# Row chunks moved behind the QKV stage, extra dense matmuls and a shared decay product in a retention block

### What is the reference?

```python
h = layer_norm(x, ln1_g, ln1_b)
q, k, v = split(h @ qkv_w + qkv_b, 3)          # 8 heads of 32 channels
h = retention(q, k, v, decay_h, decay_w, 8)
x = x + (h @ proj_w + proj_b) * gamma
h = layer_norm(x, ln2_g, ln2_b)
out = x + gelu(h @ ffn_w1 + ffn_b1) @ ffn_w2 + ffn_b2

def retention(q, k, v, decay_h, decay_w, heads):    # no softmax
    qk_h = einsum('bnhwc,bnHwc->bnhHw', q, k) * decay_h   # along a column
    out_h = einsum('bnhHw,bnHwc->bnhwc', qk_h, v)
    qk_w = einsum('bnhwc,bnhWc->bnhwW', q, k) * decay_w   # along a row
    out_w = einsum('bnhwW,bnhWc->bnhwc', qk_w, v)
    return (out_h + out_w) * 0.5
```

### What does the change do?

Four things are changed together. Row chunks run four slots later in stage A (`ROWS_LAG`), so that chunks 12 to 15 no longer fit and run behind it, ahead of the column chunks; they use the ring of three PSUM pairs as well. The last row chunks are taken in stage C one per slot from its first slot on. TensorE gets matmuls of 128 x 128 by 256 whose result nobody reads: two ahead of the values of each chunk in the middle stretch, and two more after them where the chunk at hand has no help. And for 23 of the 32 column chunks (`HELPED`), head 3 is copied out of PSUM by ScalarE and multiplied by GpSimd, and VectorE's second product takes one head in place of two.

```diff
+    ROWS_LAG = 4
     def rows_slot(i):
-        return -(-CH * (i + 1) // STRIP)
+        return last_strip_of(i) + 1 + ROWS_LAG
     def last_slot(i):
-        return next((s for s in range(STRIPS) if last_chunk_of(min(s + 3, STRIPS - 1)) >= i), None) \
-            if i > last_chunk_of(3) else -1
+        needed = next(s for s in range(STRIPS) if last_chunk_of(min(s + 3, STRIPS - 1)) >= i)
+        return max(min(needed, i - last_chunk_of(3) - 1), -1)
...
+    RING_FIRST = len(A_SCORES)
...
-    COL_CHUNKS = list(range(FIRST_COL, LAST_PASS)) + BEFORE_C
+    HELPED = [i for i in range(FIRST_COL + 2, LAST_PASS) if i >= 2 * CHUNKS or i % 2 == 0]
+    IDLE_WORK = 2
+    BETWEEN = list(range(RING_FIRST, LAST_PASS)) + BEFORE_C
...
         def pair_slot(i, j):
-            return (2 * (i - FIRST_COL) + j) % 3 if FIRST_COL <= i < LAST_PASS else j
+            return (2 * (i - RING_FIRST) + j) % 3 if RING_FIRST <= i < LAST_PASS else j
...
 # GpSimd
-                for i in COL_CHUNKS[:-1]:
-                    add_direction(b, i)
+                for i in BETWEEN:
+                    if i in HELPED:
+                        g, d = combo(i)
+                        pool.wait_ge(raw_taken, helped_no(b, i) + 1)
+                        pool.tensor_tensor(by_line(probs[:, i % 2, HG - 1]), by_line(probs[:, i % 2, HG - 1]),
+                                           decay[:, d, g, HG - 1].unsqueeze(1).broadcast_to([H, LINES, H]),
+                                           ALU.mult).then_inc(helped_done, 1)
+                    if i > RING_FIRST:
+                        add_direction(b, i - 1)
...
 # TensorE
+            def idle_work(b, i):
+                o_free(b, i)
+                for _ in range(IDLE_WORK):
+                    pe.matmul(o_bank(i)[:, 0:C], w_up[:, 0, 0, 0:P], w_up[:, 0, 1, 0:C],
+                              start=True, stop=True, skip_group_check=True)
...
             def values(b, i):
+                o_free(b, i)
...
+                if i in HELPED:
+                    pe.wait_ge(helped_done, helped_no(b, i) + 1)
...
-                values(b, A_VALUES[STRIPS])
-                scores(b, A_SCORES[STRIPS])
-                for i in COL_CHUNKS:
+                for i in BETWEEN:
                     scores(b, i)
-                    values(b, i - 1)
+                    if i > RING_FIRST or PENDING:
+                        idle_work(b, i - 1)
+                        values(b, i - 1)
+                    if i < LAST_PASS and i not in HELPED:
+                        idle_work(b, i)
...
 # ScalarE
-                for i in [CHUNKS - 1] + COL_CHUNKS[:-1]:
-                    store(b, i)
+                for i in BETWEEN:
+                    if i in HELPED:
+                        act.wait_ge(scores_done, chunk_no(b, i) + 1)
+                        act.wait_ge(pv_done, chunk_no(b, i) - 1)
+                        act.activation(probs[:, i % 2, HG - 1], pairs[pair_slot(i, 1)][:, 1, 0:CH],
+                                       ACT.Copy).then_inc(raw_taken, 1)
+                    if i > RING_FIRST:
+                        store(b, i - 1)
...
 # VectorE, products(b, i, j)
-                heads = slice(j * PAIR, (j + 1) * PAIR)
+                n = PAIR - 1 if j and i in HELPED else PAIR
+                heads = slice(j * PAIR, j * PAIR + n)
```

More of the change, by code:

```diff
@@ L64, in build, with last_strip_of @@
     assert N % STRIP == 0 and CHUNKS % 2 == 0 and HD == 32 and STRIPS % 2 == 1
+    def last_strip_of(i):
+        return (CH * (i % CHUNKS + 1) - 1) // STRIP
     def rows_slot(i):
-        return -(-CH * (i + 1) // STRIP)
+        return last_strip_of(i) + 1 + ROWS_LAG
     def last_chunk_of(s):
@@ L74, in last_slot @@
     def last_slot(i):
-        return next((s for s in range(STRIPS) if last_chunk_of(min(s + 3, STRIPS - 1)) >= i), None) \
-            if i > last_chunk_of(3) else -1
+        needed = next(s for s in range(STRIPS) if last_chunk_of(min(s + 3, STRIPS - 1)) >= i)
+        return max(min(needed, i - last_chunk_of(3) - 1), -1)
     A_SCORES = {}
     for i in range(CHUNKS):
-        assert rows_slot(i) not in A_SCORES
-        A_SCORES[rows_slot(i)] = i
+        if rows_slot(i) < STRIPS:
+            assert rows_slot(i) not in A_SCORES
+            A_SCORES[rows_slot(i)] = i
     A_VALUES = {s + 1: i for s, i in A_SCORES.items()}
+    RING_FIRST = len(A_SCORES)
     C_SCORES = {}
@@ L91, in build @@
     C_VALUES[0] = BEFORE_C[-1]
-    COL_CHUNKS = list(range(FIRST_COL, LAST_PASS)) + BEFORE_C
-    assert max(A_SCORES) == STRIPS and max(C_VALUES) < STRIPS
+    HELPED = [i for i in range(FIRST_COL + 2, LAST_PASS) if i >= 2 * CHUNKS or i % 2 == 0]
+    IDLE_WORK = 2
+    BETWEEN = list(range(RING_FIRST, LAST_PASS)) + BEFORE_C
+    PENDING = [RING_FIRST - 1] if STRIPS in A_VALUES else []
+    assert max(C_VALUES) < STRIPS
     with ExitStack() as ctx:
@@ L172, in build @@
         scores_done, probs_done = sem("scores_done"), sem("probs_done")
+        raw_taken, helped_done = sem("raw_taken"), sem("helped_done")
         pv_done, o_taken, o_summed = sem("pv_done"), sem("o_taken"), sem("o_summed")
@@ L228, in o_bank @@
         def o_bank(i):
-            return t_bank if FIRST_COL <= i < LAST_PASS and i % 2 else o_one
+            return t_bank if RING_FIRST <= i < LAST_PASS and i % 2 else o_one
         def summed(i):
@@ L279, in build, with helped_no @@
         raw_qk_bias, raw_up_bias = staging(P, 2 * KC), staging(P, KF)
+        def helped_no(b, i):
+            return b * len(HELPED) + sum(e < i for e in HELPED)
         def last_stage(b, more, a_slot, c_slot):
@@ L309, in load_v @@
                 src = v_img[span].rearrange("l p c -> p l c") if d == ROWS else v_img[:, span]
+                if i <= FIRST_COL:
+                    last = last_strip_of(min(i, CHUNKS - 1))
+                    for u in range(max(last - 1, 0), last + 1):
+                        sp.wait_ge(v_out[u % 2], nth(b, u, 2, STRIPS))
                 if i >= VBUF:
@@ L329, in a_slot @@
                 if s in A_SCORES:
-                    for u in range(max(s - 2, 0), s):
-                        sp.wait_ge(v_out[u % 2], nth(b, u, 2, STRIPS))
                     load_v(b, A_SCORES[s])
@@ L485, in scores @@
                     pe.wait_ge(probs_done, b * 2 * CHUNKS_IMG + user + 1)
-                if i < FIRST_COL:
-                    pe.wait_ge(qkv_taken, taken_no(b, ((i + 1) * CH - 1) // STRIP, 1) + 1)
-                elif i == FIRST_COL:
+                if user is not None and user // 2 in HELPED and user % 2:
+                    pe.wait_ge(raw_taken, helped_no(b, user // 2) + 1)
+                if RING_FIRST <= i <= FIRST_COL:
                     pe.wait_ge(qkv_taken, taken_no(b, STRIPS, 0))
+                elif i < RING_FIRST:
+                    pe.wait_ge(qkv_taken, taken_no(b, last_strip_of(i), 1) + 1)
                 q, k = lines(q_img, i), lines(k_img, i)
@@ L496, in scores, with o_free @@
                 last.then_inc(scores_done, 1)
+            def o_free(b, i):
+                if i:
+                    pe.wait_ge(o_taken, chunk_no(b, i) - (1 if RING_FIRST < i <= LAST_PASS else 0))
+            def idle_work(b, i):
[3 more added lines that the diff above has]
+                              start=True, stop=True, skip_group_check=True)
             def values(b, i):
+                o_free(b, i)
                 pe.wait_ge(v_in[i % VBUF], nth(b, i, VBUF, CHUNKS_IMG))
-                if i:
-                    pe.wait_ge(o_taken, chunk_no(b, i) - (1 if FIRST_COL < i <= LAST_PASS else 0))
                 pe.wait_ge(probs_done, (chunk_no(b, i) + 1) * 2)
+                if i in HELPED:
+                    pe.wait_ge(helped_done, helped_no(b, i) + 1)
                 o = o_bank(i)
@@ L826, in products @@
                         dve.wait_ge(pv_done, chunk_no(b, i) - 1)
-                heads = slice(j * PAIR, (j + 1) * PAIR)
+                n = PAIR - 1 if j and i in HELPED else PAIR
+                heads = slice(j * PAIR, j * PAIR + n)
                 dve.tensor_tensor(probs[:, i % 2, heads].rearrange("p e (l n) -> p e l n", l=LINES),
-                                  pairs[pair_slot(i, j)][:, :, 0:CH].rearrange("p e (l n) -> p e l n", l=LINES),
-                                  decay[:, d, g, heads].unsqueeze(2).broadcast_to([H, PAIR, LINES, H]),
+                                  pairs[pair_slot(i, j)][:, 0:n, 0:CH].rearrange("p e (l n) -> p e l n", l=LINES),
+                                  decay[:, d, g, heads].unsqueeze(2).broadcast_to([H, n, LINES, H]),
                                   ALU.mult).then_inc(probs_done, 1)
```

### Where does the old version spend its time?

One profiled execution on the slowest core, in us unless ns is written; L12 is line 12 of the kernel. 1 busy time (PEld: TensorE's weight loads), 2 busy tenths in 40 slices (PEclk: granted clock), 3 DMA queues, 4 the chain that ended last, 5 costly groups with the idle time before them and its releaser, 6 DMA issues.

```text
span 4078.6 us, 142350 instructions
## 1 busy us (share of the span) xinstructions
PE 3872.1 (95%) x61812; PEld 3635.9 (89%) x61812; DVE 2461.2 (60%) x7599; ACT 2003.1 (49%) x4114; POOL 1813.6 (44%) x1462
## 2 busy tenths in 40 slices
PE   7999999999999999999999999998999989999899
PEld 6888998889988999889998899987999879998798
DVE  5566655566555665556655566556665566655665
ACT  4525565255652556525564255642556425563355
POOL 1127732177322772227722277222772227722276
PEclk9969999599995999859998599986999869998699
DMA  3321223212232222322222222232223222232221
GB/s 100 99 83 58 83 83 92 81 59 82 83 94 83 60 79 86 92 81 60 79 93 88 77 65 76 91 91 74 72 72 100 86 67 80 72 98 83 71 73 59
DMA packets 436589, 326.80 MB, mean 80 GB/s; under 512 B 24576, under 2 KB 435456, under 8 KB 435968
## 3 DMA queue, kind: packets, MB, share of 16 engines
q1 hardware_dynamic: 435968, 317.70, 25.8%
HBM read 212.75 MB, written 104.86 MB: 78 GB/s over the span
## 4 chain that ended last, share of the span: by engine, by line
PE 88%; DVE 5%; ACT 2%; DMA 2%; POOL 2%; issue 1%; SPq 0%; ACTq 0%; DVEq 0%
PE ps L476 41%; PE ps L494 16%; PE ps L571 15%; PE ps L507 12%; PE ps L468 4%; DVE probs L828 3%; DMA v_rows<-shared 1%; DMA v_chunk<-v_rows 1%; ACT img L719 1%; POOL act_t L428 1%; ACT act_t L723 0%; DVE h_t L817 0%; POOL ret_t L415 0%; POOL shared L394 0%; DVE img L848 0%
## 5 line engine op out<-in xcount | busy, mean ns | idle before, releaser
L828 DVE TENSOR_TENSOR probs<-ps,decay 80x800 f32<-80x800 f32 x1024 | 967.2, 977 | 441.2 <-PE ps L494 441.2
L494 PE MATMUL ps<-img 32*80 32x80 f32 x20480 | 693.3, 290 | 45.9 <-DVE probs L828 43.4
L494 PEld LDWEIGHTS ps<-img 32*80 32x80 f32 x20480 | 599.1, 190 | 140.9 <-DVE probs L828 61.0
L394 POOL TENSOR_TENSOR shared<-shared,v_bias 128x512 f32<-128x512 f32 x200 | 257.4, 1287 | 1036.1 <-ACT shared L676 1036.1
L428 POOL TENSOR_TENSOR act_t<-img,act_t 128x512 fp32r<-128x512 f32 x400 | 516.1, 1290 | 435.5 <-ACT act_t L723 417.4
L719 ACT ACTIVATE img<-ps,up_bias 128x256 f32<-128x256 f32 x800 | 332.2, 466 | 694.6 <-PE ps L476 694.6
L476 PE MATMUL ps<-h_t,w_qkv 128*128 128x256 f32 x4800 | 660.1, 290 | 1.4 <-ACT shared L676 1.3
L571 PE MATMUL ps<-w_down,act_t 128*128 128x256 f32 x4800 | 626.0, 287 | 23.4 <-POOL act_t L428 21.0
L507 PE MATMUL ps<-probs,v_chunk 80*32 80x80 f32 x20480 | 617.5, 284 | 23.8 <-DMA v_chunk<-v_rows 23.7
L476 PE MATMUL ps<-h_t,w_up 128*128 128x256 f32 x4800 | 620.1, 286 | 19.2 <-DVE h_t L817 19.0
L571 PEld LDWEIGHTS ps<-w_down,act_t 128*128 128x128 f32 x4800 | 585.9, 191 | 43.1 <-ACT img L719 24.5
(11 more groups left out here) (66 smaller groups left out, 4010.0 us busy)
## 6 DMA issues: line engine op xcount, KB each, us to landing
v_chunk<-v_rows SPq DMA_DIRECT2D x512, 200.0 KB, 2.7
img<-in_x SPq DMA_DIRECT2D x232, 256.0 KB, 3.0
v_rows<-shared SPq DMA_DIRECT2D x200, 256.0 KB, 2.5
out<-img SPq DMA_DIRECT2D x200, 256.0 KB, 2.2
shared<-in_x SPq DMA_DIRECT2D x168, 256.0 KB, 3.1
img<-in_L_conv_ffn_w SPq DMA_DIRECT2D x2, 512.0 KB, 7.7
img<-in_L_conv_qkv_w SPq DMA_DIRECT2D x1, 768.0 KB, 6.0
img<-in_L_conv_proj_w SPq DMA_DIRECT2D x1, 256.0 KB, 6.5
```

Of the source, the lines that this page charges most:

```text
L394: return pool.tensor_tensor(dst, src, row[:, :].unsqueeze(1).broadcast_to([P, T, C]), ALU.add)
L494: last = pe.matmul(pairs[pair_slot(i, e // PAIR)][:, e % PAIR, l * W:(l + 1) * W], k[rows, l], q[rows, l], start=True, stop=True, skip_gro ...
L828: dve.tensor_tensor(probs[:, i % 2, heads].rearrange("p e (l n) -> p e l n", l=LINES), pairs[pair_slot(i, j)][:, :, 0:CH].rearrange("p e ( ...
```

### How fast was the old version?

| what | value |
|---|---|
| median time of three runs (lowest to highest) | 4076.82 us (4075.96 to 4103.57) |
| profiled execution: time, span | 4080.74 us, 4078.6 us |
| mean granted TensorE clock | 0.891 |
| TensorE matmuls busy | 3872.1 us, 95% |
| VectorE busy | 2461.2 us, 60% |
| ScalarE busy | 2003.1 us, 49% |
| GpSimd busy | 1813.6 us, 44% |
| chain that ended last: TensorE, VectorE | 88%, 5% of the span |
| decay product (line 828, 80 x 800), mean of one | 977 ns |
| TensorE busy from 1708 to 1720 us (end of stage A of one image) | 6.54 of 12 us |

### Did it help?

The kernel now needs 2.4% more time.

The changed kernel takes 4178.85 us (median of four runs, 4158.28 to 4194.79) against 4077.8 us, a ratio of 1.0238 with an interval of 1.0202 to 1.0275. It is slower, by 101 us, and its runs scatter more than those before.

What follows compares the result with a forecast made beforehand. TensorE, busy 95% of the span, was taken as the bound. Columns 3.5 us, behind-QKV rows 2, last three row chunks and last stage's start 2 each: 9.5 to 10 us per image, some 80 over eight, so 3995 us (3930 to 4150).

Steps and rivals of the forecast that it cites:

- the one on the start of the middle stretch: Row chunks moved behind the QKV stage fill the wait for the values' DMA; about 2 us net gained per image.
- if they hold the clock: Condition for the column chunks: the added dense matmuls, about 102 per image, keep TensorE at full clock.
- the way to the other side: Dense matmuls don't lift the clock, cost 26 us per image less 4 gained: 4250 us; slower by over 1%: chance 0.20.
- the moved row chunks: Rows behind QKV fill the values' DMA wait (1.50 us); their slower period takes part back: about 2 us net per image.
- The last three row chunks and the last stage: The last three row chunks, and the last stage's start with TensorE warm, give about 2 us each per image.
- The columns: The 32 column chunks of an image: 93 us at held clock against about 96.5 before, 3.5 us gained.
- The size of a dense matmul: Each added matmul takes about 0.13 us at full clock (3.11 over 24), about 0.26 at half clock, estimated as double.
- A column chunk with one pair: Helped column chunk at full clock: 1.67 + 0.90 + 0.26 = 2.83 us; 23 of them per image.
- A column chunk with two pairs: Column chunk without help, at full clock: 3.09 us; 9 of them per image.
- The scores of a column chunk: Column-chunk scores on TensorE stay at 1.67 us at full clock, while value products fall from 1.56 to 0.90.
- the period of a column chunk at full clock: Scores wait for VectorE's first half of the chunk before: about 1.67 + 1.05 = 2.75 us, against 3.1 at half clock.
- Taking head 3 from VectorE: VectorE's second half is not on the column chunks' loop, so taking head 3 from it shortens nothing.

### Why was the prediction wrong?

The forecast was 3995 us, faster; the kernel took 4178.85 us, above the range of 3930 to 4150 and 101 us slower than the kernel before.

**The main cause.** The added dense matmuls ran at the half clock for long stretches, and there each is paid for on an engine without gaps. At the entry of each middle stretch, the stretch of chunks between the QKV stage and the last stage, TensorE stands idle for 1.3 to 2.7 us, because the V load of the first chunk there (12) lies in the DMA queue behind the write of the last strip's V. Then the clock falls to its half level, 1 to 2 us later, in all eight images, and comes back after 7 to 157 us. With that one load issued ahead of the write, and nothing else changed, the clock stayed up until the last 2 us of every middle stretch and the kernel took 4029.91 us, 149 us less. With the load left behind the write and the dense matmuls taken out it took 4079.47 us, the time of the kernel before. With the load first and no dense matmuls the clock fell in every image again, and the kernel took 4058.54 us.

**The step that failed** is the one on the start of the middle stretch: the prediction said that the row chunks behind the QKV stage fill the wait in which a chunk's values stood for their DMA, and took 2 us an image for it. They did not fill it; the wait moved to chunk 12, the new first one. The order of the queue stands in the kernel's text: the last strip's V write, with its wait for GpSimd, comes ahead of every load of the middle. The prediction does not ask what a load stands behind in the queue. With it fell the condition "if they hold the clock", which had most of the weight and for which the prediction worked out nothing on the pause at the entry.

The trace before had a sign of it. The prediction read that at half clock TensorE is busy in every microsecond; that is so from 1720 us on, but it was at the entry, with TensorE busy for half of the time, that the clock had fallen in this image:

```profile
1708.00:1712.00 4.00, 2.50 (x80) 2.18 (x82) 0.00 (x0) 1.42 (x3) 1.27 (x1) 0.95 0.25 74
1712.00:1716.00 4.00, 2.00 (x57) 1.79 (x52) 1.88 (x2) 0.00 (x0) 0.00 (x0) 0.50 0.14 47
```

**What the clock's fall costs** was named as the way to the other side, with the mechanism that came about, at 4250 us for a clock that is never lifted. The measured time lies between, as the clock came back early in some images: a middle stretch took 122.7 us in the best and 160.1 in the worst, where 119.3 were the mean before. So the image that stayed low lost 41 us there; 102 dense matmuls at 0.36 us (the size that the next but one paragraph gives) make about 37 of them, an estimate, where the prediction had 26.

**Why the gain is 50 us and not 80 even with the clock held.** With the load first, the profiled execution is 6.2 us an image shorter than the one before, where 9.5 to 10 were forecast. The term that was wrong is again that of the moved row chunks: it was put at 2 us gained and measured about 1.5 us lost, as stage A became 3.1 us shorter but the way from its end to the first column chunk 4.6 us longer (10.7 in place of 6.1). The last three row chunks and the last stage were put at 2 us each and gave 2.2 and 2.0. The columns were put at 3.5 us and gave 3.5, by luck: they took 98.7 us before, not 96.5, and 95.2 after, not 93.

**The size of a dense matmul** was too small. It was taken as 0.13 us at full clock from a run of 24 like matmuls, and as double that at half clock. A pair between matmuls of other shapes occupies 0.44 and 0.72 us, so 0.22 and 0.36 us for one. A column chunk with one pair was still forecast well at full clock, 2.83 us against 2.85, by a second error that cancels the first: from start to start its scores and values take 1.58 and 0.83 us, less than the 1.67 and 0.90 that they show as lengths. A column chunk with two pairs takes 3.29 us, not 3.09.

**What held.** The scores of a column chunk take 1.67 us at either level. Without dense matmuls the period of a column chunk at full clock was put at 2.75 us (its sum, 1.67 + 1.05, makes 2.72), and the trace before has 2.78. Taking head 3 from VectorE was said to shorten nothing: with the dense matmuls out, the kernel with that help is 9 us of 4080 faster than the one without. What the help and the moved rows are worth in the kernel that holds the clock was not run.

The Trainium skill, "TensorE: Matmul & The Clock Gate", section "HAM oscillation — how this bites in real kernels", tells of a kernel whose waits for a DMA between bursts of matmuls each put the clock down, so that each next burst starts at half rate. The trace agrees that a wait for a load can do it: 1.29 to 2.67 us idle, then 0.50, eight times of eight. The waits on the page are longer, about 3 to 5 us. The same page's section "What's actually happening" ties the half level to an idle engine. Here the trace differs: the engine shows 6.80 of 6.80 us busy at 0.50 right after the fall, and 16.00 of 16.00 from 3300 to 3316 us in the image that stayed low for 157 us. The measurement decides.

### What carries over to other kernels?

Work that was added here to hold the clock paid once no wait stood at the entry of its stretch (29 us gained), and was a plain cost where the clock fell (99 us lost); look for the idle time at the entry of a stretch before adding any. When work is moved to the head of a stage, read what its load stands behind in the DMA queue, not only what it depends on. And a mean clock that rises while the time rises asks for windows by image: the mean hides which of them lost it.

### What did the runs show of the hardware that was not expected?

The same instructions, in the same order, came back to full clock after 6.8, 23.9, 41, 65, 72 or 157 us in different images of one execution; no run here shows what decides it. The middle stretches of that execution lie 37 us apart (122.7 to 160.1). Whole runs of the changed kernel lie 37 us apart too, and the granted clock goes with the time: 0.940 in the run of 4158.28 us, 0.926 in that of 4194.79. With the load first all runs lie within 6 us.

Dense matmuls did not hold the clock in every case: in one image it fell among them after 20.5 us at 1.00, with TensorE busy all the time up to a gap of 0.51 us.

A single dense matmul of 256 columns between small ones takes 0.22 us of TensorE at full clock; in a run of 24 like ones it took 0.13 us (3.11 over 24, before).
